# Eight expert weights turned ahead of the ranks, six instead of five early tiles, gates' turn and second biases at the end

## What was changed

`expert_weights` and ScalarE's copies follow a new order (`WEIGHT_ORDER`) over new banks (`WEIGHT_BANK`). Eight of the 16 are turned ahead of the rank products, in between the turns and projections of the context and the steps behind them; before, all 16 came after. The filler products `keep_busy` go from 12 to 6. The turn of the gates and the products with the second biases, with VectorE's copies, go behind the last tile. `FIRST` goes from 5 to 6, with more room for its arrays and one more spare block. GpSimd fills the spare rows only after the first keys are written.

```diff
@@ -34,12 +34,14 @@
 NT = (PAIRS - E) // P + E
 ROW = D + 2
 
-FIRST = 5
+FIRST = 6
 
 TURNS = [(0, 4, 0), (4, 6, 1), (6, 8, 6)]
+WEIGHT_ORDER = [0, 1, 6, 7] + list(range(8, 16)) + [2, 3, 4, 5]
+WEIGHT_BANK = [1, 1, 0, 7, 6, 1, 4, 5] + [7, 6, 4, 5] * 2
 
 SPARE = [[j] for j in range(FIRST)] + [list(range(FIRST + b, NT, 3)) for b in range(3)]
-XS_CUTS = [(FIRST, 7), (0, FIRST), (7, 12), (12, 18), (18, NT)]
+XS_CUTS = [(FIRST, 8), (0, FIRST), (8, 12), (12, 18), (18, NT)]
 WST = 1032
 
 PAIR_OF = [0, 1, 0, 1, 2, 0, 1, 2, 0, 1, 2, 0, 1, 2, 0, 1]
...
@@ -456,6 +458,7 @@
                 pool.wait_ge(s["m_mb"], n)
                 pool.sem_inc(s["pool_at"], 1)
             tile_in(plan[0:1, 1:2], s["cb"], s["kv"], 1, True)
+            pool.wait_ge(s["kc"], 2)
             nc.gpsimd.memset(fill[:, :, :], 0.0).then_inc(s["fill"], 1)
             pool.wait_ge(s["fill"], 1)
             nc.gpsimd.iota(fill[:, :, ROW - 1].bitcast(I32), [[P, len(SPARE)]], base=PAIRS, channel_multiplier=1).then_inc(s["fill"], 1)
@@ -995,9 +998,6 @@
             stage(1)
             slot_rows(1)
             places(2)
-            for k in range(2):
-                dve.wait_ge(s["gT_ps"], k + 1)
-                nc.vector.tensor_copy(epi_e[:, 512 * k:512 * k + 512], bank[0:E, 6 + k, :]).then_inc(s["gT_sb"], 1)
             for j in range(FIRST):
                 if j + 3 < FIRST:
                     places(j + 3)
@@ -1018,6 +1018,9 @@
                     slot_rows(j + 2)
                 gated(j)
 
+            for k in range(2):
+                dve.wait_ge(s["gT_ps"], k + 1)
+                nc.vector.tensor_copy(epi_e[:, 512 * k:512 * k + 512], bank[0:E, 6 + k, :]).then_inc(s["gT_sb"], 1)
             dve.wait_ge(s["b2ps"], 1)
             nc.vector.tensor_tensor(x2, x2, bank[:, 6:8, :].rearrange("p a (t d) -> p (a t) d", d=D), ALU.add).then_inc(s["b2ps"], 1)
             dve.wait_ge(s["b2ps"], 2)
@@ -1125,27 +1128,45 @@
             act.wait_ge(s["pv"], n * 8 + 4)
             act.sem_inc(s["ex"], 1)
             nc.scalar.preload_act_table(ACT.Sqrt)
-            for part, (t0, t1, b) in enumerate(TURNS):
+            def weights_out(n0, n1):
+                for n_th in range(n0, n1):
+                    k = WEIGHT_ORDER[n_th]
+                    act.wait_ge(s["wtb_ps"], n_th + 1)
+                    dst = w1T[:, k, :, :] if k < E else w2T[:, k - E, :, :]
+                    nc.scalar.activation(dst, bank[:, WEIGHT_BANK[n_th], :].rearrange("p (a b) -> p a b", a=FT), ACT.Copy).then_inc(s["wtb_sb"], 1)
+
+            def context_out(part):
+                t0, t1, b = TURNS[part]
                 act.wait_ge(s["cq_ps"], part + 1)
                 nc.scalar.activation(ctxqT[:, t0 * P:t1 * P], bank[:, b, 0:(t1 - t0) * P], ACT.Copy).then_inc(s["cq_sb"], 1)
+
+            weights_out(0, 1)
+            context_out(0)
+            weights_out(1, 3)
+            context_out(1)
+            context_out(2)
             for t in range(QT):
                 act.wait_ge(s["x2s"], 2 * (t // 4) + 2)
                 nc.scalar.activation(squared[:, t, :], x2[:, t, :], ACT.Square, bias=lgx[:, t, E:XE], accum_out=ln[:, 0, t:t + 1]).then_inc(s["gtexp"], 1)
+            weights_out(3, 4)
             act.wait_ge(s["sqrt2"], 1)
             nc.scalar.activation(ln[:, 1, :], ln[:, 0, :], ACT.Sqrt).then_inc(s["gtexp"], 1)
             nc.scalar.preload_act_table(ACT.Exp)
+            weights_out(4, 6)
             act.wait_ge(s["gt"], GATE_STEPS)
             nc.scalar.activation(soft, soft, ACT.Exp).then_inc(s["gtexp"], 1)
+
+            def rows_out(t0, t1):
+                for t in range(t0, t1):
+                    nc.scalar.activation(rows[1][:, t, 0:D], x2[:, t, :], ACT.Identity, scale=ln[:, 3, t:t + 1], bias=ln[:, 4, t:t + 1]).then_inc(s["cq_sb"], 1)
+
+            weights_out(6, 10)
+            act.wait_ge(s["sqrt2"], 7)
+            rows_out(0, 4)
+            weights_out(10, 12)
             act.wait_ge(s["xs_fill"], 16 * len(SPARE))
-            for k in range(16):
-                if k == 6:
-                    act.wait_ge(s["sqrt2"], 7)
-                if k in (6, 11):
-                    for t in range(4 * (k == 11), 4 * (k == 11) + 4):
-                        nc.scalar.activation(rows[1][:, t, 0:D], x2[:, t, :], ACT.Identity, scale=ln[:, 3, t:t + 1], bias=ln[:, 4, t:t + 1]).then_inc(s["cq_sb"], 1)
-                act.wait_ge(s["wtb_ps"], k + 1)
-                dst = w1T[:, k % 8, :, :] if k < 8 else w2T[:, k - 8, :, :]
-                nc.scalar.activation(dst, bank[:, 4 + k % 4, :].rearrange("p (a b) -> p a b", a=FT), ACT.Copy).then_inc(s["wtb_sb"], 1)
+            weights_out(12, 16)
+            rows_out(4, 8)
             nc.scalar.preload_act_table(ACT.Gelu_apprx_tanh)
             for j in range(NT):
                 act.wait_ge(s["hps"], j + 1)
@@ -1502,15 +1523,16 @@
             sums_turn(0)
 
             sums_turn(1)
-            def expert_weights(k0, k1):
-
-                pe.wait_ge(s["w1_in" if k0 < E else "w2_in"], 16)
-                for k in range(k0, k1):
-                    if k >= 4:
-                        pe.wait_ge(s["wtb_sb"], k - 3)
+            def expert_weights(n0, n1):
+
+                for n_th in range(n0, n1):
+                    k, b = WEIGHT_ORDER[n_th], WEIGHT_BANK[n_th]
+                    pe.wait_ge(s["w1_in" if k < E else "w2_in"], 16)
+                    if b in WEIGHT_BANK[0:n_th]:
+                        pe.wait_ge(s["wtb_sb"], max(m for m in range(n_th) if WEIGHT_BANK[m] == b) + 1)
                     for a in range(FT):
                         src = w1raw[:, a, k, :] if k < E else w2raw[:, k - E, a * P:(a + 1) * P]
-                        last = nc.tensor.transpose(bank[:, 4 + k % 4, a * P:(a + 1) * P], src, ident[:, :])
+                        last = nc.tensor.transpose(bank[:, b, a * P:(a + 1) * P], src, ident[:, :])
                     last.then_inc(s["wtb_ps"], 1)
 
             def context_turned(part):
@@ -1525,18 +1547,28 @@
                     last = mm(bank[:, 2 + t // 2, 256 * (t % 2):256 * (t % 2) + D + XE], ctxqT[:, t * P:(t + 1) * P], wo_x, start=True, stop=True)
                 return last
 
+            pe.wait_ge(s["u_dve"], 4)
+            expert_weights(0, 1)
             pe.wait_ge(s["u_dve"], 5)
             context_turned(0)
+            expert_weights(1, 2)
             projected(0).then_inc(s["at_ps"], 1)
+            expert_weights(2, 3)
             pe.wait_ge(s["u_dve"], 10)
+            pe.wait_ge(s["wtb_sb"], 2)
             context_turned(1)
             context_turned(2)
             projected(1)
             projected(2).then_inc(s["at_ps"], 1)
-            keep_busy(b6, 12)
+            expert_weights(3, 4)
+            pe.wait_ge(s["cq_sb"], 3)
+            expert_weights(4, 6)
             pe.wait_ge(s["x2s"], 4)
+            expert_weights(6, 8)
+            keep_busy(bank[:, 2, :], 6)
             pe.wait_ge(s["gt"], GATE_STEPS - 1)
             pe.wait_ge(s["tconst"], 7)
+            pe.wait_ge(s["wtb_sb"], 3)
             mm(bank[:, 3, 0:QT * E], before_b[:, :], oh_b[:, :], start=True, stop=False)
             for t in range(1, QT):
                 last = mm(bank[:, 3, t * E:QT * E], ones_b[:, :], oh_b[:, 0:(QT - t) * E], start=False, stop=(t == QT - 1))
@@ -1587,18 +1619,20 @@
                     last = mm(bank[:, 6 + t // 4, (t % 4) * P:(t % 4 + 1) * P], epi_e[:, t * P:(t + 1) * P], b2_sb[:, :], start=True, stop=True)
                 last.then_inc(s["b2ps"], 1)
 
-            expert_weights(0, E)
             expert_weights(E, 2 * E - 2)
             pe.wait_ge(s["slot"], 5)
             tile_rows(0)
             expert_weights(2 * E - 2, 2 * E)
+            pe.wait_ge(s["wtb_sb"], 6)
             tile_rows(1)
-            pe.wait_ge(s["gt"], GATE_STEPS + 4)
-            pe.wait_ge(s["wtb_sb"], 2 * E)
-            for t in range(QT):
-                last = nc.tensor.transpose(bank[0:E, 6 + t // 4, (t % 4) * P:(t % 4 + 1) * P], g[:, 9, t * E:(t + 1) * E], ident[:, :])
-                if t % 4 == 3:
-                    last.then_inc(s["gT_ps"], 1)
+            def gates_turn():
+                pe.wait_ge(s["gt"], GATE_STEPS + 4)
+                pe.wait_ge(s["wtb_sb"], 2 * E)
+                for t in range(QT):
+                    last = nc.tensor.transpose(bank[0:E, 6 + t // 4, (t % 4) * P:(t % 4 + 1) * P], g[:, 9, t * E:(t + 1) * E], ident[:, :])
+                    if t % 4 == 3:
+                        last.then_inc(s["gT_ps"], 1)
+
             up(0)
             for j in range(FIRST):
                 if j + 1 < FIRST:
@@ -1606,8 +1640,6 @@
                 if j + 2 < FIRST:
                     tile_rows(j + 2)
                 down(j)
-                if j == 1:
-                    b2_products()
             slots_turn(FIRST)
             slots_turn(FIRST + 1)
             up(FIRST)
@@ -1617,6 +1649,8 @@
                 if j + 2 < NT:
                     slots_turn(j + 2)
                 down(j)
+            gates_turn()
```

(11 more changed lines are left out.)

## The program it belongs to

```python
x = x + cross_attention(layernorm(x), ctx, ctx, mask, ...)      # 1024 queries, 6404 keys, 16 heads
xn = layernorm(x)
probs = softmax(xn @ gate_w.T)                                  # 8 experts
topk_probs, topk_idx = top_k(probs, 2)
h = gelu(xn @ w1[expert] + b1[expert])                          # 128 -> 512, for both experts of a token
y = h @ w2[expert] + b2[expert]                                 # 512 -> 128
x = x + sum over the 2 experts of (topk_probs * y)
```

## The kernel as it stood

| what | value |
|---|---|
| median of 3 runs (lowest, highest) | 302.0 us (301.39, 306.68) |
| profiled execution, its own time | 301.35 us |
| its span | 299.6 us |
| TensorE matmuls / ScalarE / VectorE / GpSimd, share of the span | 86% / 75% / 60% / 28% |
| mean granted TensorE clock | 0.979 |

### One profiled run, no edit

One profiled execution on the slowest core, in us unless ns is written; L12 is line 12 of the kernel. 1 busy time (PEld: TensorE's weight loads), 2 busy tenths in 40 slices (PEclk: granted clock), 3 DMA queues, 4 the chain that ended last, 5 costly groups with the idle time before them and its releaser, 6 DMA issues.

```text
span 299.6 us, 6554 instructions
## 1 busy us (share of the span) xinstructions
PE 258.2 (86%) x1955; PEld 129.8 (43%) x1958; DVE 178.8 (60%) x460; ACT 225.6 (75%) x366; POOL 83.5 (28%) x137
## 2 busy tenths in 40 slices
PE   1589988999999999999999999987789998999930
PEld 1555645221212121212221212126578997999920
DVE  3799985454636364545455545667696926676623
ACT  3458786999999999999999999971788414546610
POOL 8894005100101010101010103203027862764530
PEclk9999999999999999999999999999899999999985
DMA  6999973101010101010101010499201118111114
GB/s 205 323 404 401 345 170 83 31 20 44 0 44 0 44 5 39 12 32 13 31 13 31 13 31 13 114 419 213 49 11 44 38 56 211 56 47 38 35 50 186
DMA packets 29028, 29.32 MB, mean 98 GB/s; under 512 B 15357, under 2 KB 22929, under 8 KB 28880
## 3 DMA queue, kind: packets, MB, share of 16 engines
q1 hardware_dynamic: 27552, 26.21, 28.8%
q0 software_dynamic: 1456, 2.86, 3.1%
HBM read 21.62 MB, written 7.45 MB: 97 GB/s over the span
## 4 chain that ended last, share of the span: by engine, by line
PE 43%; ACT 23%; issue 9%; DVE 8%; POOL 8%; DMA 6%; ACTq 2%; DVEq 0%; SPq 0%; POOLq 0%
PE bank L1415 11%; ACT arenaB L1113 11%; PE bank L1434 10%; ACT w2T L1113 10%; POOL xs_dram L504 6%; PE bank L1562 4%; PE bank L1570 4%; PE bank L1283 4%; PE bank L1245 2%; POOL ys_dram L508 2%; DMA ys_dram<-arenaB,mask_u 2%; DMA x_sb<-in_x_dram 1%; DMA arenaA<-ys_dram 1%; DMA mask_u<-xs_dram 1%; PE bank L1525 1%
## 5 line engine op out<-in xcount | busy, mean ns | idle before, releaser
L784 DVE TENSOR_TENSOR arenaA<-bank,arenaA 128x512 f32<-128x512 f32 x80 | 55.3, 691 | 55.9 <-PE bank L1434 55.9
L1113 ACT ACTIVATE arenaB<-bank 128x1024 f32<-128x1024 f32 x80 | 78.2, 1075 | 0.5 <-PE bank L1415 0.5
L1113 ACT ACTIVATE w2T<-bank 128x1024 f32<-128x1024 f32 x80 | 76.5, 1094 | 0.0
L1415 PE MATMUL bank<-qS,keys 64*128 64x512 bf16 x330 | 59.3, 385 | 6.4
L1415 PEld LDWEIGHTS bank<-qS,keys 64*128 64x128 bf16 x330 | 14.3, 93 | 90.5 <-ACT arenaB L1113 44.9
L1155 ACT ACTIVATE mask_u<-bank,arenaB 128x128 f32<-128x128 f32 x92 | 26.0, 370 | 29.3 <-PE bank L1562 29.3
L424 POOL CAST keep<-flags 128x1 f32 x12 | 3.2, 269 | 144.7 <-DVE arenaC L674 123.5
L1434 PE MATMUL bank<-arenaB,vcur 128*32 128x512 f32 x320 | 42.6, 605 | 0.1
L1434 PE MATMUL bank<-w2T,vcur 128*32 128x512 f32 x320 | 42.6, 605 | 0.0
L1562 PE MATMUL bank<-arenaB 128*128 128x128 f32 x184 | 24.7, 279 | 1.3 <-DVE arenaB L970 1.3
L1570 PE MATMUL bank<-arenaB,mask_u 128*128 128x128 f32 x184 | 24.5, 276 | 0.7 <-ACT mask_u L1155 0.7
(11 more groups left out here) (324 smaller groups left out, 360.7 us busy)
## 6 DMA issues: line engine op xcount, KB each, us to landing
mask_u<-in_L_ffn_w_dram SPq DMA_DIRECT2D x2, 2048.0 KB, 10.5
mask_u<-in_mask_BxSxS_bk_dram SPq DMA_DIRECT2D x6, 560.5 KB, 12.5
ctx_sb<-in_ctx_dram SPq DMA_DIRECT2D x3, 768.0 KB, 13.3
qS<-qparts_dram SPq DMA_DIRECT2D x4, 448.0 KB
mask_u<-in_mask_BxSxS_bk_dram SPq DMA_DIRECT2D x6, 240.0 KB, 10.8
keys_in<-kparts_dram SPq DMA_DIRECT2D x40, 32.0 KB
xs_dram<-w1T SPq DMA_DIRECT2D x3, 390.0 KB, 15.1
mask_u<-in_mask_BxSxS_bk_dram SPq DMA_DIRECT2D x1, 1121.0 KB, 7.9
```

The source lines that it names most:

```text
L784: nc.vector.tensor_tensor(a, bank[:, 4 + k % 2, :], a, ALU.add).then_inc(s["ac"], 1)
L1113: nc.scalar.activation(probs[u % 8], bank[:, b:b + 2, :].rearrange("p a b -> p (a b)"), ACT.Exp, scale=SCALE).then_inc(s["ex"], 1)
L1415: last = mm(bank[:, score_bank(u, hides) + a, :], keys[rows, g, :], qS[rows, g, cols], start=not hides, stop=True, tile_position=(64 * a, 0))
```

## Expected

Bounds: VectorE's chain to about 222 us, then 16 GpSimd row scatters beside TensorE, after 250 us TensorE at 1.9 us a tile. Restart 0.5 + 1.27 us later against 1.9 us saved, net about -0.1: 301.3 us, range 299.0 to 303.5.

## Measured

New time over old: 1.004, so close to no change.

| what | before | after |
|---|---|---|
| median of 15 runs (lowest, highest) | 301.57 us (300.83, 306.68) | 303.14 us (301.25, 306.69) |
| ratio to before, 95% interval | | 1.004 (1.0023 to 1.0056) |
| profiled execution / its span | 301.35 / 299.6 us | 306.51 / 304.8 us |

In it TensorE's clock was also down to 0.50 between 45 and 55 us, long before the change, and everything behind attention stands 4.5 us later in it (the turn of the sums starts at 206.55 us against 202.07).

What follows compares the result with a forecast made beforehand.

Steps and rivals of the forecast that it cites:

- the restart behind the sixth scatter: TensorE's restart at the fourth gathered tile: 0.5 + 1.27 us later, one tile fewer behind it gives 1.9 us, net about -0.1.
- the place behind the last tile: Gates' turn (1 us) and second biases (2 us) go where the result waits for tokens' rows until 294 us: free.
- their 3.8 us: Eight weights leave TensorE's stretch behind the ranks; first made-up rows wait for VectorE's places, so most of 3.8 us becomes idleness.
- the strongest way to the other side: TensorE idles some 5 us before the first made-up rows, clock granted lower, early stretch ends 2 us later: 303.5 us.
- the case with the clock kept: The forecast's main sum, without the lower clock after TensorE's idling before the first made-up rows: net about -0.1 us.
- The chain ahead of the slots: One weight between first projection and second context turn: about 0.5 us more on the chain to slots and scatters.

## Review

### Why the prediction was wrong

I forecast 301.3 us, a little faster than the 302.0 of before, with up to 303.5 in the range. The kernel took 303.14 us in the median, and its ratio to the kernel before was 1.004 (1.0023 to 1.0056): slower. The time lies in the range, the direction is wrong.

**The main cause: the sixth early tile.** With all weights turned late and the gates' turn and second biases last, six early tiles took 301.65 us and five took 298.96: 2.7 us for the sixth, or 2.4 by the ratios to the kernel before (0.9996 and 0.9915). In the changed kernel itself, going back to five tiles gave 299.09 us instead of 303.14, 4 us less (2.8 by the ratios, 0.9947 and 1.004). TensorE saves a tile (1.7 us in the traces), but the fourth gathered tile may be stored only when the first one's rows have landed, and this stands behind GpSimd's scatters of all early tiles and behind the read that these need. Until then TensorE waits; with the weights late, its restart came 3.9 us later for the sixth tile. Putting two of the six early scatters behind the first three gathered tiles' took a kernel with six tiles, and with TensorE's gap filled, from 301.54 to 299.05 us (0.9985 to 0.9918), level with five tiles and not below.

**The step that failed: the restart behind the sixth scatter.** I had named this route, and summed it as 0.5 us for a weight on the chain and 1.27 us for the scatter, against 1.9 us saved, "about -0.1 us". The mechanism was right and the sizes were not: the sixth tile alone moves the restart by 3.9 us where the sum had 1.27, and the 0.5 us did not come. Its scatter cost 1.8 us and not 1.27, since neighbours were stretched as well; the rest, which I left out, is 0.9 us in the 16 row scatters (one more places operation of VectorE beside them: one of them took 2.01 us), 0.3 us in landing and 0.9 us up to the first early scatter, in the read: VectorE, which waits for it, went on at 252.41 us against 249.30, 5.2 us behind the landing with six tiles and 4.3 with five.

**Moving the gates' turn and second biases was not merely free.** I called the place behind the last tile free and gave this part no gain on the path. Alone it took the kernel from 301.56 to 298.96 us (0.9915, 0.9895 to 0.9935), the largest gain in this study. The 16 row scatters got 1.8 us shorter from first to last issue: two that had taken 2.4 us beside VectorE's work no longer did. I had priced TensorE's work and not what VectorE's work beside them costs GpSimd. In the changed kernel most of that is lost again: its 16 row scatters take 22.65 us from first to last issue, before 22.83, as three of them took 1.77 to 2.00 us beside VectorE's work. So this part is worth 2.6 us by itself and the sixth tile takes it back: six tiles with late weights and the gates last are level with the kernel before (0.9996, 0.997 to 1.0021).

**The weights ahead.** I said that most of their 3.8 us would turn into idleness before the first made-up rows; it did, 4.66 us of it. I kept the lost clock for the strongest way to the other side, at 303.5 us, and it happened: TensorE's clock fell from 1.00 to 0.50 in the gap, and the first rows took 3.75 us instead of 2.02. Filling the gap with idle products, with six tiles, brought the ratio from 1.004 to 0.9985 (0.9953 to 1.0017), about 1.7 us; with five tiles it brought nothing in the medians (299.20 and 299.09 us), and in their traces the restart came 38.17 us behind the first row scatter instead of 38.72. So the lost clock is the second cause, and in the medians it counts with six tiles only; why is open. In the traces with six tiles, filling the gap brought the restart from 43.36 to 42.67 us behind the first row scatter, and the row scatters alone got that much shorter (22.65 to 21.90 us), as they fell differently against VectorE's work. The rest of the 1.7 us is not located, and in the filled kernel's trace the clock fell a second time, behind 2.47 us of waiting at the restart. I took the case with the clock kept for the likeliest, and it was not. That the measured 303.14 us lies near the 303.5 of the lost clock is in good part luck: the clock accounts for about 1.7 us, where the sixth tile costs more.

**The chain ahead of the slots.** I added 0.5 us for a weight between projection and context turn. It cost nothing there: from the turn of the sums to the rank products it was 14.45 us in the changed kernel and 14.49 in the kernel with only the gates and second biases moved, both at full clock. In the trace before it was 15.03, as TensorE, nearly idle ahead of the first projection, had its clock at 0.50 from 209 to 211 us, and 8 products took 2.20 us instead of 1.20. I had read the clock in windows of 5 us only from 215 us on. That fall is no fixed property of late weights: of three traces with all weights late two show it and one does not, and of five with weights ahead none does.

**Together,** by the ratios to the kernel before, one part added after the other: the gates' turn and second biases last make 0.9915, the sixth tile raises that to 0.9996, and the weights ahead raise it to 1.004. That is 2.6 us won, then 2.4 and 1.3 us lost, and 1.2 us slower in the end.

### What to carry to other kernels

When the same engine issues the stores of early and late work in order, count an extra early item by the chain of issues, landings and reads that later buffers wait for, not only by the products that it saves; and try another order of the issues, which here was worth 2.5 us. Work that looks off the path, here VectorE's, can have a price where it runs beside GpSimd's indirect transfers: look at how long each of these takes, one by one. Work moved out of a stretch leaves a gap, so look at the granted clock behind it in windows of a microsecond or two; and before a lower clock in one trace is put down to the code, look at the same instructions in another trace.

### Not expected of the hardware

An indirect scatter of 128 rows keeps GpSimd for 0.96 us when alone and kept it for 1.8 to 2.4 us where it started less than half a microsecond behind the start of a VectorE comparison of 128x1024 elements that is followed by copies. Timeline of GpSimd, and of VectorE, in the kernel with late weights and six tiles:

```profile
241.04 2.01 POOL L505 DMA_INDIRECT xs_dram<-arenaA,ctx_sb  x1 [0.30 <-issue]
```

```profile
240.98 1.22 DVE L952 TENSOR_TENSOR ctx_sb<-arenaA 128x1024 f32<-128x1024 f32 x1
242.11 0.42 DVE L982 COPY arenaB<-w1T 128x512 f32 x1
...
242.52 0.42 DVE L984 COPY arenaB<-w2T 128x512 f32 x1
```

The scatter ends at 243.05 us, just behind the second copy at 242.94. Started 0.6 us behind such a comparison one took 1.48 us, beside copies alone 1.17, and in the middle of two comparisons in a row, before their copies, 1.09. So it is not the comparison alone that costs; and the scatter of 2.36 us before ended 0.8 us behind its copies, which this picture does not explain.

And TensorE's clock fell in the kernel before with no single gap over 1.5 us: it had 0.66 us of work between 206 and 208 us and 0.41 in the next, and was at 0.50 by 209 us. Its windows there:

```profile
206.00:208.00 2.00, 0.66 (x4) 0.42 (x4) 1.82 (x5) 0.05 (x1) 1.93 (x8) 1.00 1.23 166
208.00:209.00 1.00, 0.41 (x2) 0.41 (x3) 0.96 (x2) 0.54 (x1) 0.44 (x4) 0.77 1.28 213
209.00:210.00 1.00, 1.00 (x6) 1.00 (x6) 0.97 (x3) 0.00 (x0) 0.00 (x0) 0.50 1.25 160
```

In the kernel with only the gates' turn and second biases moved, TensorE has the same instructions and the same 0.66 us of work there, and the clock did not fall:

```profile
206.00:208.00 2.00, 0.66 (x4) 0.42 (x4) 1.83 (x5) 0.24 (x1) 1.93 (x8) 1.00 1.29 178
208.00:209.00 1.00, 0.59 (x5) 0.60 (x6) 0.96 (x3) 0.35 (x1) 0.25 (x3) 1.00 1.21 188
209.00:210.00 1.00, 0.61 (x6) 0.40 (x4) 0.97 (x2) 0.00 (x0) 0.00 (x0) 1.00 1.26 196
```

So such a stretch can cost the clock in one execution and not in another; what decides it is not shown here.
